# Residual tokens in a buffer of their own, copied by GpSimd into the rows to be scattered

## What was changed

h3 gets a contiguous buffer `h3_tok`. At tick 20 GpSimd waits until the scatters of the chunk before have landed and copies h3 into its columns of `rows`. VectorE's write of h3 now waits for GpSimd's copy of the chunk before instead of for the scatters, and GpSimd's scatter waits for the copy of its chunk. Two small setup rows move into the room of `wnew`. `need_routed` moves, its text is unchanged.

```diff
--- before.py
+++ after.py
@@ -106,7 +106,7 @@
 BACK_DVE = ("mask3a", "mask3b", "max3", "sub3", "sum3", "rec3", "p3", "y3",
             "bny", "lny", "zy", "h3", "bn4", "ln4", "x4",
             *(f"s4_{r}" for r in range(2 * IMGS)), "qm0", "qm1", "rsum", "on")
-BACK_POOL = ("epsy", "rstdy", "eps4", "rstd4", "x4b")
+BACK_POOL = ("epsy", "rstdy", "eps4", "rstd4", "x4b", "h3copy")
 ROUTE_PE = ("tT", "gate", "rank")
 ROUTE_ACT = ("tTa", "tTb", "gexp")
 ROUTE_DVE = ("y4", "bn5", "ln5", "z5", "t5", "glog", "gmax", "gsub",
@@ -233,7 +233,7 @@
         x4b_tok = x4_tok
         rows = sb("rows", [TT, NT, ROW])
         t_tok = rows[:, :, 0:D]
-        h3_tok = rows[:, :, D:2 * D]
+        h3_tok = sb("h3_tok", [TT, NT, D])
         v4 = sb("v4", [QA, 2, IMGS, H, 32])
         m4 = sb("m4", [QA, 2, 128])
         r4 = sb("r4", [TT, NT * H])
@@ -262,8 +262,7 @@
         wt = trigf[:, 1536:1536 + C * PS * PS].rearrange("d (b c a) -> d b c a", b=PS, c=C)
         su_col = sb("su_col", [128, 8])
         we_col = sb("we_col", [128, HD])
-        bq_row = sb("bq_row", [1, 2, NJ, 32])
-        bk_row = sb("bk_row", [1, 2, NJ, 32])
+        bq_row, bk_row = (wnew[0:1, 2 * k:2 * k + 2].rearrange("p g (j i) -> p g j i", j=NJ) for k in range(2))
         odd_w = attn_flat[0:C * PS, 1024:1024 + PS // 2 * D]
 
 
@@ -374,6 +373,11 @@
 
         dve_waited, pool_waited, sp_waited, act_waited = (sem(f"{n}_waited") for n in ("dve", "pool", "sync", "act"))
 
+        def need_routed(eng, c):
+
+            if not isinstance(c, int) or c > 0:
+                eng.wait_ge(routed, 80 * c)
+
         def take_waits(engine, waited):
 
             engine.sem_inc(waited, 1)
@@ -572,10 +576,16 @@
                     nc.gpsimd.tensor_tensor(x4b_tok[:, :, :], x4_tok[:, :, :],
                                             bo_row[0:TT].unsqueeze(1).to_broadcast([TT, NT, D]),
                                             ALU.add).then_inc(b_pool, 1)
+                if tick == 20:
+                    need_routed(pool, c)
+                    take_waits(pool, pool_waited)
+                    nc.gpsimd.tensor_copy(rows[:, :, D:2 * D], h3_tok[:, :, :]).then_inc(b_pool, 1)
 
             def route(tick, c):
                 if tick == 9:
                     need(pool, r_dve, ROUTE_DVE, "run", c)
+                    take_waits(pool, pool_waited)
+                    need(pool, b_pool, BACK_POOL, "h3copy", c)
                     take_waits(pool, pool_waited)
                     if isinstance(c, int) and c == CHUNKS - 1:
                         pool.wait_ge(padded, 16 * E * PADS)
@@ -847,7 +857,7 @@
                     need(dve, b_dve, BACK_DVE, "zy", c)
                     need(dve, b_pool, BACK_POOL, "rstdy", c)
                     need(dve, n_pool, NORM_POOL, "hb3", c)
-                    need_routed(dve, c)
+                    need(dve, b_pool, BACK_POOL, "h3copy", c - 1)
                     for t in range(NT):
                         i = v.scalar_tensor_tensor(out=h3_tok[:, t], in0=z_tok[:, t], scalar=rstd["y"][:, t:t + 1],
                                                    in1=hb3_tok[:, t], op0=ALU.mult, op1=ALU.add)
@@ -957,11 +967,6 @@
                     if isinstance(c, int) and c == CHUNKS - 2:
                         need(dve, r_dve, ROUTE_DVE, "run", c)
                         v.tensor_copy(pad_start[:, :], run[0:1]).then_inc(padded_at, 1)
-
-            def need_routed(eng, c):
-
-                if not isinstance(c, int) or c > 0:
-                    eng.wait_ge(routed, 80 * c)
 
             dve.wait_ge(su_dve, SU_DVE)
```

## The computation

```python
h = h + _L1_attn_ref(_layernorm(h, axis=-1), ...)   # the inner part returns layernorm(x + o) * gamma + beta
h = h + _L1_ffn_ref(_layernorm(h, axis=-1), ...)    # h is the residual, "h3" in the kernel
...
# in _L1_ffn_ref
h = _layernorm(x + o, ln1_g, ln1_b)
t = h.reshape(b * s, d)
probs = jax.nn.softmax(t @ gate_W + gate_b, axis=-1)
idx = jnp.argmax(probs, axis=-1)
gw = jnp.max(probs, axis=-1)
```

## Baseline

| | before |
|---|---|
| time, median of 3 runs | 2957.78 us (2953.19 to 2971.46) |
| the profiled execution's own time | 2960.66 us |
| its span in the trace | 2958.9 us |
| PE busy | 2155.6 us (73%) |
| DVE busy | 2092.8 us (71%) |
| ACT busy | 1671.7 us (56%) |
| POOL busy | 701.4 us (24%) |
| chain that ended last, shares | PE 38%, DVE 24%, issue 14%, ACT 11%, POOL 7%, DMA 4% |

### Profiler output for the unedited kernel

How to read it: one execution, slowest core, us unless ns; L and a number is a source line. 1 busy time by engine, 2 the same in 40 slices (tenths; PEclk the granted TensorE clock), 3 DMA queues, 4 the chain that set the end, 5 groups by cost and what they waited for, 6 DMA issues and landing times.

```text
span 2958.9 us, 56080 instructions
## 1 busy us (share of the span) xinstructions
PE 2155.6 (73%) x20869; PEld 1428.0 (48%) x20869; DVE 2092.8 (71%) x4229; ACT 1671.7 (56%) x1521; POOL 701.4 (24%) x547
## 2 busy tenths in 40 slices
PE   3577777777877787777776777777777766755698
PEld 3434454545454444545453545454544534343587
DVE  2578878786868786877868786878786876532233
ACT  0275666575757475666666565757475666612243
POOL 1112131222213130413121222223130302020245
PEclk6687878796878787788879797978787876855799
DMA  7503030303121120303030303121120000021675
GB/s 94 69 13 48 13 43 3 49 10 41 17 38 21 22 36 13 45 13 46 7 48 6 49 10 40 18 38 21 22 36 1 10 1 9 1 75 35 188 240 156
DMA packets 166493, 121.73 MB, mean 41 GB/s; under 512 B 40343, under 2 KB 157015, under 8 KB 166224
## 3 DMA queue, kind: packets, MB, share of 16 engines
q1 hardware_dynamic: 122256, 88.94, 19.2%
q10 hardware_dynamic: 29632, 14.62, 1.9%
q0 software_dynamic: 14336, 14.46, 1.8%
HBM read 95.64 MB, written 23.02 MB: 40 GB/s over the span
## 4 chain that ended last, share of the span: by engine, by line
PE 38%; DVE 24%; issue 14%; ACT 11%; POOL 7%; DMA 4%; SPq 1%; DVEq 0%; POOLq 0%; ACTq 0%
DVE kbuf L798 6%; PE psum L1330 6%; PE psum L1395 6%; ACT trig_buf L1130 6%; PE psum L1504 5%; PE psum L1518 4%; POOL rstd L519 3%; DVE m L865 3%; ACT trig_buf L1197 3%; DMA out_dram<-attn_room,tail_ids 3%; DVE bn L726 2%; DVE kbuf L806 2%; PE psum L1315 2%; DVE x_room L739 2%; PE psum L1350 1%
## 5 line engine op out<-in xcount | busy, mean ns | idle before, releaser
L1130 ACT ACTIVATE trig_buf<-kbuf 128x2320 f32<-128x2320 int16 x512 | 1067.8, 2135 | 124.4 <-PE psum L1395 91.8
L1395 PE MATMUL psum<-trig_buf,trig_w 128*32 128x290 f32 x8192 | 694.6, 466 | 131.5 <-ACT trig_buf L1130 125.7
L798 DVE TENSOR_SCALAR kbuf<-x2T,lut_s,lut_b 128x580 int16<-128x580 f32 x1024 | 620.5, 667 | 6.9 <-ACT x2T L1093 6.9
L1395 PEld LDWEIGHTS psum<-trig_buf,trig_w 128*32 128x32 f32 x8192 | 238.8, 120 | 445.5 <-ACT trig_buf L1130 229.0
L808 DVE TENSOR_SCALAR kbuf<-kbuf 128x4640 int16<-128x4640 int16 x256 | 354.5, 1385 | 8.8
L1330 PE MATMUL psum<-packed,patch_w 96*128 96x143 f32 x1024 | 213.6, 387 | 89.1 <-POOL packed L543 81.5
L516 POOL TENSOR_SCALAR ve<-mv 116x5 f32<-116x5 f32 x80 | 29.6, 370 | 945.1 <-DVE mv L731 945.1
L1330 PEld LDWEIGHTS psum<-packed,patch_w 96*128 96x128 f32 x1024 | 201.2, 279 | 103.7 <-POOL packed L543 83.2
L1197 ACT ACTIVATE trig_buf<-psum 73x1160 f32<-73x1160 f32 (+1 forms) x128 | 145.0, 1133 | 183.2 <-PE psum L1504 183.0
L865 DVE TENSOR_REDUCE m<-psum 73x8 f32<-73x1160 f32 (+1 forms) x128 | 173.6, 1356 | 90.5 <-PE psum L1486 90.5
L1504 PE MATMUL psum<-qk_room 32*73 32x145 f32 (+1 forms) x2048 | 148.4, 431 | 113.0 <-ACT trig_buf L1197 109.9
(11 more groups left out here) (299 smaller groups left out, 3454.9 us busy)
## 6 DMA issues: line engine op xcount, KB each, us to landing
patches<-in_x_dram SPq DMA_DIRECT2D x192, 143.0 KB, 4.3
patches<-in_x_dram SPq DMA_DIRECT2D x192, 142.3 KB, 5.9
expert_rows<-pad_rows SPq DMA_DIRECT2D x58, 129.0 KB, 3.0
trig_buf<-expert_rows SPq DMA_DIRECT2D x29, 258.0 KB
trig_buf<-in_L_ffn_W_dram ACTq DMA_DIRECT2D x29, 256.0 KB
trig_buf<-in_L_ffn_W_dram SPq DMA_DIRECT2D x29, 256.0 KB
trig_w<-expert_rows SPq DMA_DIRECT2D x10, 258.0 KB
trig_w<-in_L_ffn_W_dram ACTq DMA_DIRECT2D x10, 256.0 KB, 4.0
```

The lines of the kernel that those rows point to most:

```text
L798: i = v.tensor_scalar(kbuf[:, b, 1, j], x2T[:, :], lut_s[:, n:n + 1], lut_b[:, n:n + 1], ALU.mult, ALU.add)
L1130: a.activation(trig_buf[:, g % 2, cs], kbuf[:, g % KB, cs], ACT.Sin, bias=MINUS_PI, scale=FROM_LUT).then_inc(t_act, 1)
L1395: i = mm(acc_ps[32 * j:32 * j + 32, half, 0:HALF], trig_w[:, at:at + 32], trig_buf[:, g % 2, cs, j, HALF * half:HALF * half + HALF], start ...
```

## Timing with the edit

New time over old: 1.0028, so close to no change.

| | before | after |
|---|---|---|
| time, median of 20 runs each | 2957.83 us (2952.53 to 2971.46) | 2967.31 us (2963.25 to 2971.43) |
| the profiled execution's own time | 2960.66 us | 2970.65 us |
| its span | 2958.9 us | 2968.9 us |
| PE busy | 2155.6 us | 2168.9 us |
| DVE busy | 2092.8 us | 2099.6 us |

The ratio is 1.0028 with a 95% interval of 1.0017 to 1.0039: slower by 9.5 us, a third of a per cent. The number of matmuls is the same, yet PE is busy 13.3 us longer.

What follows compares the result with a forecast made beforehand. The prediction took a chain of waits to set the time: 2957.8 us, less 10 us of VectorE's wait for the scatters, plus 7 us for the copy's hold on VectorE, gave 2955 us, range 2941 to 2972 us.

Steps and rivals of the forecast that it cites:

- The wait's worth: VectorE's h3 write waits 20.7 us for the earlier chunk's scatters in five chunks; half, about 10 us, was to return.
- a chunk of 160.5 us with a wait against one of 156.2 us without: Chunks from 1385.14 and 1545.62, scatters to scatters: taken to show that some of the wait reaches the chunk's period.
- The copy on VectorE: GpSimd's tick 20 copy meets VectorE's normalization: 0.5 to 0.7 us in 16 chunks, 8 to 11 us, taken as 7.
- The 3.15 us against 1.37 us: Normalization time beside a 2.10 us GpSimd copy against its usual time; read as VectorE standing for most of the copy.
- The 1.2 us allowed for strided columns: Length allowed for GpSimd's added 116x640 copy per chunk, where a like copy takes 0.71 us.
- ScalarE's queue absorbs a part of the hold: Part of VectorE's 8 to 11 us hold by the copy was to be absorbed there, so 7 us was taken.
- 2957.8 - 10 + 7: Time before, less 10 us of returned wait, plus 7 us for the copy's hold on VectorE: 2955 us.
- The way to the other side: Strided copy stops VectorE 1.2 us or more per chunk, 20 us, rstd replaces the wait: 2978 us; slower-by-over-1% chance 0.04.

## Looking back

### Why the prediction was right and where it was wrong

The forecast was 2955 us in a range of 2941 to 2972, as 10 us given back by the removed wait less 7 us for the copy. The measured 2967.3 us lies in the range, but the sign of the change was wrong: 9.5 us slower. That the time lies so near the forecast is partly luck: a gain of 13.7 us and a loss of 17.1 us, neither of them in the forecast in that size, nearly cancel.

**The main cause.** The change gained 13.7 us in the last three chunk lengths of the loop and lost 17.1 us in the 12 chunks before them, the latter because TensorE was granted its low level, 1.2 GHz, for longer: 64.3 us of a chunk on average and not 58.6. Chunk after chunk settled at 160.4 us. A group of 16 matmuls in the last third of the chunk, 2.5 us long when the clock has risen and up to 4.0 us when it has not, took over 3.5 us in 11 of the 12 chunks, and in five of them before; 15.6 of the 17.1 us were lost between its start and the end of the chunk. The loss is not the copy's work: without the copy the kernel took 2966.8 us, as much as with it. Nor is it any other work: with 0.18 us more delay a chunk in front of a VectorE normalization, that kernel without the copy took 2957.1 us and had the slow group in five chunks; and the complete change, with the copy done at the end of the body, took 2951.3 us and had it in six.

**The wait's worth: right in size, but hidden in the time.** I took half of the 20.7 us of waiting for the scatters, 10 us, as h3 also needs the rstd that GpSimd works out behind them. Together with the waits for the rstd, VectorE's waiting ahead of h3 fell from 25.7 to 15.2 us, by 10.5, and the rstd is what it now waits for. In the last two bodies h3 was written 1.6 and 5.2 us earlier in the chunk, which is 6.8 of the 13.7 us gained there. The rest goes with the clock, granted at 0.50 in a stretch of 10 us there before and at 0.98 after, and was no part of the forecast: two kernels that keep the wait, one with the copy and one with a small delay added, also took only 406 us in these last three lengths, where the kernel before took 413.4 and those without the wait 399.3 to 399.7. The other three waits lay in the middle; without them h3 comes 1.3 to 1.8 us earlier in the chunk, but the length of the middle does not show it: with the copy moved and no wait it took 1903.4 us, with the waits before 1903.1.

I had read a chunk of 160.5 us with a wait against one of 156.2 us without as a sign of what the wait costs. That reading mixed two things. A chunk of 157.8 us has no wait either, and its group of 16 matmuls is as quick as in the chunk of 160.5 us; the latter writes h3 2.0 us later and begins the group 2.7 us later, and that is the wait. The other 1.6 us lie between the chunks of 157.8 and 156.2 us, which run alike, within 0.2 us, up to 25 us in and part where the clock of the shorter one is high for a while from 84 us on. And the clock makes chunks as long without any wait: 159.95 us in the kernel before, 160.3 to 160.8 us ten times in the changed one.

**The copy on VectorE: right in mechanism, somewhat too dear.** Forecast was a hold of 0.5 to 0.7 us in the normalization behind the rstd; it met exactly that normalization and held one of its five instructions 0.38 us, 5.1 us over the span for the 7 us of the sum. The 3.15 us against 1.37 us from which I took it are two different normalizations of equal shape in the chunk; that did no harm. The 1.2 us allowed for strided columns were not needed: the copy took 0.72 us. No run shows that ScalarE's queue absorbs a part of the hold; taking the copy out altogether changed the time by 0.6 us.

**The step that failed** is the sum itself, "2957.8 - 10 + 7", which took all else as fixed. It put the change in TensorE's time at nothing, without a reason. That term was the largest: of the +17.1 us in the middle of the loop, 15.6 us stand from the group of 16 matmuls on that now ran at the low clock in 11 chunks instead of five. The trace of the kernel before held a hint: chunks without that wait took 156.2, 157.8 or 160.0 us for equal work.

**The way to the other side**, a copy that stops VectorE for 1.2 us and gives 2978 us, did not happen in the changed kernel. With the copy alone, and the wait kept, the kernel did take 2977.6 us, but with a stop of 0.38 us.

The Trainium skill, page "TensorE: Matmul & The Clock Gate", section "HAM oscillation — how this bites in real kernels", describes a loop in which the wait for a DMA in every pass lets TensorE's clock fall anew. The trace agrees as to the loop, with waits for other engines in place of the DMA: the clock falls in every chunk and is low for 57.5 to 64.3 us of it on average, and the longest low stretch, from 78 to 109 or 112 us into the chunk, begins, in the changed kernel's chunk from 1715.29, within a wait of 4.6 us for ScalarE. What the runs add is that the toll of such a loop moves by 1.4 us a chunk (158.6 to 160.0 us on average) for shifts of a few tenths.

**What stays open.** Why this order of waits sits in the long pattern was not isolated, nor were the two other things that changed with it, the new buffer and the moved setup rows; the kernels with a delay hold a further small buffer too. One thought is that the five waits for the scatters used to break an even row of equal chunks; it was only argued, and the kernel with the late copy, which has no such wait and no even row, speaks against it. Nor was the clock changed by itself, so that it decides the chunk's length rests on the matmuls' durations at either level, on the part of the chunk in which the time was lost, and on the delay that made a kernel quicker. The total low time alone does not set the length: in the changed kernel chunks of 160.4 us had 61.4 to 68.3 us of it. The 19.6 us that the copy cost beside the kept wait are only partly accounted for; 12.0 of the 17.3 us that its middle lost lie ahead of the group of matmuls. The 3.1 us before the first scatter and 3.4 us behind the last are of one profile each.

### What to carry to other kernels

- Where a loop's passes take different times for the same work, lay the granted clock of each pass beside its length before putting the difference down to a wait. Look also for one group of matmuls that is quick in some passes and slow in others. If the length follows the clock, changes worth some tenths of a per cent can come out on either side, and a forecast needs a term for it as wide as the spread of the passes.
- Judge such a change by its own stretch: here the end of the loop became 13.7 us shorter, about half of it by the removed wait, and a total that was 9.5 us worse hid it. Moving the added work to another place kept that gain and brought 2951.3 us, 16.0 us below the change, though not clearly below the kernel before (ratio 0.9986, interval 0.9968 to 1.0004).
- A test with a tiny harmless delay in place of the suspect helps to tell whether the suspect's work is the cause: here 0.18 us of it a chunk made one kernel 9.7 us quicker, and the same two lines made another 12.4 us slower.

### What the runs showed of the hardware that was not expected

- A group of 16 matmuls that begins at almost the same place of two neighbouring chunks of the kernel before, 107.86 and 107.94 us in, took 3.98 and 2.51 us, as the granted clock rose 111.7 us into the one and 108.7 us into the other.
- Chunk lengths keep to few values. In the changed kernel nine chunks on end took 160.29 to 160.56 us; in the kernel with the late copy one of 157.8 us follows upon every two of 159.9 to 160.1 us, for six chunks.
- A GpSimd copy with a destination of strided rows, 116x640, took 0.71 to 0.72 us, as long as a contiguous copy of the same size in the kernel before (0.71 us); at the end of the body, beside VectorE's tensor_scalar instructions, it took 0.97 us.
